# A delta-rule layer: the triangular inverse formed for both batches together, and the solve done with one product a head

## The edit

- B is no longer multiplied with the strict upper mask, and its scaling moves from VectorE (`make_B`) to ScalarE (`scale_B`); the constant mask goes.
- The levels of the inverse are done for both batches at once, in one bank: on VectorE half as many operations, each twice as wide; on TensorE the same number of small products.
- The inverse is carried from 64 to all 128 tokens by `half_W` and `half_X`, eight 64x64 products each, with a copy on ScalarE behind each.
- The solve is one full product a head; `solve_half`, `below_half`, `solve_rest` and VectorE's `subtract_below` go, and u is scaled in one operation a head instead of two halves.
- The order of the operations on TensorE, ScalarE and VectorE is new, that of the taps as well. The number of taps is the same.

```diff
         Yq, Xq, Wq = (sb(n, P, NB, H, Q) for n in ("Yq", "Xq", "Wq"))
+        YW = sb("YW", P, NB, H, HP)
...
         cell = [bank(f"cell{b}") for b in range(NB)]
+        inv = cell[0]
...
-            def inverse_W(s, l, b):
+            def inverse_W(s, l):
                 if l == 0:
-                    e.wait_ge(*aT_done.upto(s, b))
+                    e.wait_ge(*B_done.upto(s))
+                    e.wait_ge(*aT_done.upto(s, 0))
                 else:
-                    e.wait_ge(*Y_done[b].upto(s, l - 1))
-                for h in range(H):
+                    e.wait_ge(*Y_done.upto(s, l - 1))
+                for j in range(NB * H):
+                    b, h = divmod(j, H)
                     if l < NL:
                         k, n = LEVELS[l], Q // 2
                         for r in range(4):
                             yv = Yq[rows(r), b, h, :] if l else cst[rows(r), C_IDQ:C_IDQ + Q]
-                            i = e.matmul(cell[b][rows(r), h * n:(h + 1) * n].rearrange("p (n k) -> p n k", k=k),
+                            i = e.matmul(inv[rows(r), j * n:(j + 1) * n].rearrange("p (n k) -> p n k", k=k),
                                          Bm[rows(r), b, h * P + r * Q:h * P + (r + 1) * Q], even(yv, k), start=True, stop=True)
                     else:
                         for r in (0, 2):
-                            i = e.matmul(cell[b][rows(r + 1), h * Q:(h + 1) * Q],
+                            i = e.matmul(inv[rows(r + 1), j * Q:(j + 1) * Q],
                                          Bm[rows(r), b, h * P + (r + 1) * Q:h * P + (r + 2) * Q], Yq[rows(r), b, h, :],
                                          start=True, stop=True)
-                i.then_inc(W_mm[b].sem, 1)
-
-            def inverse_Z(s, l, b):
-                e.wait_ge(*Y_turned[b].upto(s, l - 1))
+                i.then_inc(W_mm.sem, 1)
+
+            def inverse_Z(s, l):
+                e.wait_ge(*Y_turned.upto(s, l - 1))
                 if l < NL:
-                    e.wait_ge(*W_done[b].upto(s, l))
+                    e.wait_ge(*W_done.upto(s, l))
                 else:
-                    e.wait_ge(*Wo_done[b].upto(s))
-                w = Wq[:, b, :, :].rearrange("p h q -> p (h q)")
-                for h in range(H):
+                    e.wait_ge(*Wo_done.upto(s))
+                w = Wq[:, :, :, :].rearrange("p b h q -> p (b h q)")
+                for j in range(NB * H):
+                    b, h = divmod(j, H)
                     if l < NL:
                         n = Q // 2
                         for r in range(4):
-                            i = e.matmul(cell[b][rows(r), P + h * n:P + (h + 1) * n], Xq[rows(r), b, h, :],
-                                         w[rows(r), h * n:(h + 1) * n], start=True, stop=True)
+                            i = e.matmul(inv[rows(r), W + j * n:W + (j + 1) * n], Xq[rows(r), b, h, :],
+                                         w[rows(r), j * n:(j + 1) * n], start=True, stop=True)
                     else:
+                        z = slice(W + j * Q, W + (j + 1) * Q)
                         for r in (0, 2):
-                            i = e.matmul(cell[b][rows(r), P + h * Q:P + (h + 1) * Q], Wq[rows(r + 1), b, h, :],
-                                         Xq[rows(r + 1), b, h, :], start=True, stop=True)
-                i.then_inc(Z_mm[b].sem, 1)
+                            i = e.matmul(inv[rows(r), z], Wq[rows(r + 1), b, h, :], Xq[rows(r + 1), b, h, :],
+                                         start=True, stop=True)
+                        i = e.matmul(inv[rows(1), z], Xq[rows(1), b, h, :], Wq[rows(1), b, h, :], start=True, stop=True)
+                i.then_inc(Z_mm.sem, 1)
+
+            def half_W(s):
+
+                e.wait_ge(*X_done.upto(s))
+                e.wait_ge(*X_spread.upto(s))
+                for j in range(NB * H):
+                    b, h = divmod(j, H)
+                    i = e.matmul(inv[HP:P, j * HP:(j + 1) * HP], Bm[0:HP, b, h * P + HP:(h + 1) * P], YW[0:HP, b, h, :],
+                                 start=True, stop=True)
+                i.then_inc(Wh_mm.sem, 1)
+
+            def half_X(s):
+                e.wait_ge(*Wh_done.upto(s))
+                for j in range(NB * H):
+                    b, h = divmod(j, H)
+                    i = e.matmul(inv[0:HP, j * HP:(j + 1) * HP], YW[HP:P, b, h, :], X[HP:P, b, h * P + HP:(h + 1) * P],
+                                 start=True, stop=True)
+                i.then_inc(Xh_mm.sem, 1)
             def key_state(s, b):
-                e.wait_ge(*X_done[b].upto(s))
+                e.wait_ge(*(X_full.upto(s), aT_done.upto(s, 1))[b])
                 if s:
                     e.wait_ge(*S_done.upto(s - 1, b))
                 for h in range(H):
                     i = e.matmul(cell[b][:, hs(h)], kT[:, h, hs(b)], S[:, b, hs(h)], start=True, stop=True)
-                i.then_inc(kS_mm.sem, 1)
-
-            def solve_half(s, b):
-                e.wait_ge(*y_done.upto(s, b))
-                e.wait_ge(*X_spread[b].upto(s))
-                e.wait_ge(*X_done[b].upto(s))
-                for h in range(H):
-                    i = e.matmul(cell[b][:, hs(h)], X[0:HP, b, hs(h)], y[0:HP, b, hs(h)], start=True, stop=True)
-                i.then_inc(half_mm.sem, 1)
-
-            def below_half(s, b):
-                e.wait_ge(*half_done.upto(s, b))
-                if b:
-                    e.wait_ge(*Bu_done.upto(s, b - 1))
-                else:
-                    e.wait_ge(*tok_done.upto(s))
-                for h in range(H):
-                    i = e.matmul(turn[:, hs(h)], Bm[0:HP, b, hs(h)], y[0:HP, b, hs(h)], start=True, stop=True)
-                i.then_inc(Bu_mm.sem, 1)
-
-            def solve_rest(s, b):
-                e.wait_ge(*Bu_done.upto(s, b))
-                e.wait_ge(*half_u.upto(s, b))
-                for h in range(H):
-                    i = e.matmul(cell[b][:, hs(h)], X[HP:P, b, hs(h)], y[HP:P, b, hs(h)], start=True, stop=True)
-                i.then_inc(all_mm.sem, 1)
+                i.then_inc(kS_mm[b].sem, 1)
+
+            def solve(s, b):
+                e.wait_ge(*y_done[b].upto(s))
+                e.wait_ge(*X_full.upto(s))
+                for h in range(H):
+                    i = e.matmul(cell[b][:, hs(h)], X[:, b, hs(h)], y[:, b, hs(h)], start=True, stop=True)
+                i.then_inc(all_mm[b].sem, 1)
...
-                    below_half(i - 2, 1)
+                    half_W(i - 2)
+                    half_X(i - 2)
                 if k:
                     project(i - 1, 3)
                 if c:
-                    solve_rest(i - 2, 1)
+                    solve(i - 2, 1)
+                    key_state(i - 2, 0)
+                    ffn_key(i - 2, 1)
+                    solve(i - 2, 0)
                     outputs(i - 2, 0)
                     outputs(i - 2, 1)
...
+                    inverse_Z(i - 1, 4)
                 if c:
                     attend(i - 2, 1)
                 if k:
-                    inverse_Z(i - 1, 5, 0)
-                    inverse_W(i - 1, 5, 1)
+                    inverse_W(i - 1, 5)
+                    inverse_Z(i - 1, 5)
                     ffn_key(i - 1, 0)
-                    key_state(i - 1, 0)
-                    inverse_Z(i - 1, 5, 1)
-                    ffn_key(i - 1, 1)
-                    solve_half(i - 1, 0)
-                    key_state(i - 1, 1)
-                    below_half(i - 1, 0)
-                    solve_half(i - 1, 1)
-                    solve_rest(i - 1, 0)
...
+            def scale_B(s, b):
+                e.wait_ge(*gram_mm.upto(s, b))
+                e.wait_ge(*gain.upto(s))
+                if s:
+                    e.wait_ge(*Wh_mm.upto(s - 1))
+                for h in range(H):
+                    i = e.activation(Bm[:, b, hs(h)], cell[b][:, hs(h)], ACT.Copy, scale=g[:, b, h:h + 1])
+                i.then_inc(B_done.sem, 1)
...
+
+            def spread_X(s):
+                e.wait_ge(*Y_turned.upto(s))
+                if s:
+                    for done in all_mm:
+                        e.wait_ge(*done.upto(s - 1))
                 for r in range(4):
-                    i = e.copy(quarter(X[:, b, :], r), Xq[rows(r), b, :, :])
-                i.then_inc(X_spread[b].sem, 1)
-
-            def copy_W(s, b):
-                e.wait_ge(*W_mm[b].upto(s))
-                e.wait_ge(*Z_mm[b].upto(s, NL - 2))
-                e.activation(Wq[:, b, :, :].rearrange("p h q -> p (h q)"), cell[b][:, 0:P], ACT.Copy,
-                             scale=-1.0).then_inc(Wo_done[b].sem, 1)
-
-            def join_X(s, b):
-                e.wait_ge(*Z_mm[b].upto(s))
-                if s:
-                    e.wait_ge(*all_mm.upto(s - 1, b))
+                    e.copy(quarter(X, r), each_head(Xq)[rows(r), :, :])
+                for r in range(2):
+                    i = e.copy(each_head(YW)[rows(r), :, r * Q:(r + 1) * Q], each_head(Yq)[rows(r), :, :])
```

(218 more changed lines are left out.)

526 lines of the change are left out of this document (214 added, 312 removed).

## What the kernel has to compute

```python
q, k, v = (short_conv_silu(x @ w, cw) for w, cw in ...)   # 4 taps, causal
beta = sigmoid(x @ Wb); q, k = l2norm(q), l2norm(k)
attn = -(kb @ k.T) * strict_lower        # kb = k * beta
for i in range(1, chunk):                # forward substitution: attn becomes the inverse of (1 + kb k.T)
    attn[i, :i] += attn[i] @ attn[:, :i]
u = (attn + eye) @ v_beta; w = (attn + eye) @ kb
def step(S, x):                          # over the chunks, in order
    u_i = u_i - w_i @ S
    o_i = q_i @ S + (q_i @ k_i.T * incl_lower) @ u_i
    return S + k_i.T @ u_i, o_i
ms = (dwconv(v, 3), dwconv(v, 15), dwconv(v, 31)) -> kernel_mix -> channel_mix
wts = softmax(gelu([x, means of the branches] @ fusion_w1 + b1) @ fusion_w2 + b2)
o = rms_norm(wts0 * ms + wts1 * delta + wts2 * v) @ Wo
out = x + o + sigmoid(xr @ W_r) * (relu(xk @ W_k) ** 2 @ W_v)
```

## Baseline

| quantity | value |
|---|---|
| median of 3 runs | 3913.39 us (3912.69 to 3916.91) |
| profiled execution, its own time | 3917.34 us |
| its span | 3915.5 us, granted clock 0.978 |
| PE busy | 3604.4 us, 92% |
| PEld busy | 2643.5 us, 68% |
| DVE busy | 3677.3 us, 94% |
| ACT busy | 2434.6 us, 62% |
| POOL busy | 341.4 us, 9% |
| largest group: DVE L1376, the taps, x5888 | 2475.2 us, mean 482 ns |

### Profiler output for the unedited kernel

The page is one execution under the profiler, slowest core; times in us unless marked ns, Lnnn a source line. Parts: engine busy times, 40 slices in busy tenths (PEclk is TensorE's granted clock), DMA queues, the critical chain, the costliest instruction groups (busy, mean ns, idle before and its releaser), DMA issues. The chain is left out here.

```text
span 3915.5 us, 96732 instructions
## 1 busy us (share of the span) xinstructions
PE 3604.4 (92%) x36672; PEld 2643.5 (68%) x36672; DVE 3677.3 (94%) x9616; ACT 2434.6 (62%) x8344; POOL 341.4 (9%) x368
## 2 busy tenths in 40 slices
PE   3899999999999999999999999999999999999987
PEld 3676666776676776676776776766676766766754
DVE  4999999999999999999999999999999999999994
ACT  2466666666666666666666666666666666666653
POOL 1000101001101001001001000001010011010000
PEclk8999999999999999999999999999999999999998
DMA  4000000000000000000000000000000000000000
GB/s 135 7 18 18 2 18 18 18 18 18 2 17 18 18 18 8 12 17 18 18 18 2 18 17 18 18 18 2 17 18 18 18 18 2 18 18 18 12 7 11
DMA packets 37543, 68.12 MB, mean 17 GB/s; under 512 B 7276, under 2 KB 7660, under 8 KB 37080
## 3 DMA queue, kind: packets, MB, share of 16 engines
q1 hardware_dynamic: 37080, 61.94, 4.7%
HBM read 45.16 MB, written 16.78 MB: 16 GB/s over the span
## 5 line engine op out<-in xcount | busy, mean ns | idle before, releaser
L1376 DVE SCALAR_TENSOR_TENSOR my<-vT,mw,my 128x256 f32<-128x256 f32 x5888 | 2475.2, 482 | 87.7 <-ACT my L958 79.9
L599 PE MATMUL dense<-xsh,w 128*128 128x256 f32 x2048 | 483.1, 383 | 0.0
L599 PEld LDWEIGHTS dense<-xsh,w 128*128 128x128 f32 x2048 | 370.1, 191 | 66.3 <-issue 0.3
L412 PE MATMUL front<-xsh,wq 128*128 128x256 f32 x1024 | 277.1, 431 | 10.1 <-ACT xsh L762 9.8
L412 PE MATMUL front<-xsh,wk 128*128 128x256 f32 x1024 | 236.8, 384 | 19.0 <-issue 19.0
L628 PE MATMUL dense<-wo,oT 128*128 128x512 f32 x512 | 240.9, 614 | 12.7 <-ACT oT L1059 12.6
L412 PEld LDWEIGHTS front<-xsh,wq 128*128 128x128 f32 x1024 | 216.4, 216 | 49.7 <-ACT xsh L762 13.4
L551 PE MATMUL dense<-xk,wfk 128*128 128x256 f32 x1024 | 240.6, 388 | 0.0
L412 PEld LDWEIGHTS front<-xsh,wk 128*128 128x128 f32 x1024 | 192.6, 191 | 61.9 <-issue 33.7
L412 PE MATMUL front<-xsh,wv 128*128 128x256 f32 x1024 | 231.9, 379 | 0.0
L561 PE MATMUL dense<-wr,xr 128*128 128x512 f32 x512 | 230.3, 592 | 1.3 <-DVE th L1362 1.3
(11 more groups left out here) (173 smaller groups left out, 6867.7 us busy)
## 6 DMA issues: line engine op xcount, KB each, us to landing
xa<-in_x SPq DMA_DIRECT2D x32, 512.0 KB, 4.9
xb<-in_x SPq DMA_DIRECT2D x32, 512.0 KB, 3.9
out<-xb SPq DMA_DIRECT2D x32, 512.0 KB, 2.8
w<-in_w SPq DMA_DIRECT2D x1, 2048.0 KB
wq<-in_wq SPq DMA_DIRECT2D x1, 1024.0 KB, 5.9
wk<-in_wk SPq DMA_DIRECT2D x1, 1024.0 KB, 8.3
wv<-in_wv SPq DMA_DIRECT2D x1, 1024.0 KB, 7.0
wr<-in_wrT SPq DMA_DIRECT2D x1, 1024.0 KB
```

Source lines behind the costliest of these rows:

```text
L412: i = e.matmul(by_batch(front[pair % 2][:, c * W:(c + 1) * W]), wt[:, k, hs(c0 + c)], xsh[s % 2][:, k, :, 1:1 + P], start=(k == 0), stop=( ...
L599: e.matmul(by_batch(o), w1[:, k, hs(2 * pair + c)], xsh[s % 2][:, k, :, 1:1 + P], start=(k == 0), stop=False)
L1376: i = e.scalar_tensor_tensor(o, vT[:, c, :, off:off + P], mw[:, col:col + 1], o, ALU.mult, ALU.add)
```

## Measured

The edit saved 2.6% of the run time.

The changed kernel takes 3810.53 us (median of 4 runs, 3810.14 to 3813.7) against 3913.04 us before (4 runs, 3910.45 to 3916.91): a ratio of 0.9739, 95% interval 0.9722 to 0.9756, or 102.5 us less. That is inside the stated range of 3715 to 3860 us, and 40.5 us above the predicted 3770 us.

A forecast was written before the change was run, and what follows sets the result against it. VectorE was taken to bound the kernel, TensorE close behind; after VectorE's 5.7 us relief, TensorE bounds and handoffs make a trip 113.8 us. That is 4.5 us less over 32 trips, 144 us, giving 3770 us, between 3715 and 3860 us.

The forecast's parts named there:

- VectorE bounds the kernel, with TensorE close behind.: In a mid-run trip of about 118.3 us, VectorE is busy 114.6 us and sets the length; TensorE is busy 110.9 us.
- VectorE's relief of 181 us, 5.7 us a trip: VectorE loses B's scaling 69.1, the subtraction between halves 44.3, inverse masks 23, Y updates 23 and transposes 21 us.
- Scaling of B as 69.1 us taken off the bound: Moving the scaling of B from VectorE to ScalarE takes 69.1 us of the whole run off the bounding engine.
- TensorE, relieved by 0 to 2.4 us a trip, takes over as the bound.: TensorE loses half products, 218.5 us, gains full product and carry products, stands at 108.5 to 111 us a trip and bounds.
- ScalarE gains some 2 us a trip and stays off the path.: ScalarE, at 76 us a trip, takes on some 2 us more and still doesn't set the trip's length.
- A slack of 3 to 4 us for handoffs.: With VectorE and TensorE level, handoffs between them take 3 to 4 us a trip, so a trip takes 113.8 us.
- The rival: New serial chain at the trip's head idles TensorE 7 us more, adding 2.5 us a trip, 3993 us; slower: chance 0.09.

## Review

### Why the prediction was right in direction and range, and wrong in its sum

**Main cause.** The kernel gained 102.5 us. A trip at full clock went from 118.01 to 115.00 us, and VectorE's side of it accounts for all of that. Once a trip, between the last tap of one chunk and the first of the next, VectorE has no taps to fill in and waits for the channel mix. Outside this stretch it is busy but for 0.8 us a trip. There its work fell from 102.24 to 100.81 us, mostly by the wider and fewer operations of the inverse and by the subtraction that the single solve saves, and the time from 103.04 to 101.53 us: half of the gain. The other half is the stretch itself, 13.49 us in place of 14.97 us. It is shorter because VectorE now takes up the taps of head 0 first, which ScalarE has ready sooner: the same order of these taps alone in the old kernel also made the stretch 13.5 us.

**What the old order would have allowed.** Neither half was free there. With only the taps of head 0 put first the old kernel took 3912.95 us, ratio 0.9992: VectorE's waits at the masks of the inverse, nearly all for TensorE, rose from 9.5 to 39.1 us. Relieved of 120 us of VectorE's taps and nothing else it gained 49 us, with 38.1 us of waits at the masks and 36.8 us at the subtraction of the state. Relieved also of an estimated 106 us of TensorE's products it gained 35 us; at full clock these two kernels took 116.56 and 116.33 us a trip, so TensorE's lighter load gave 0.2 us, and a lower clock took more. In the changed kernel the masks don't wait for TensorE at all, with or without those taps. What removed that wait stays open: one chain of the inverse for both batches, one solve instead of three stages, TensorE's lighter load and its new order came together, and no run takes the first, the second or the last away alone. TensorE's total idle time is no sign of it: 313.4 us against 311.1 us before.

**"VectorE bounds the kernel, with TensorE close behind."** Half right. Both are on the path, at different places. In the old order, the taps lead to the channel mix, that to four blocks of the hidden layer that run on TensorE without a gap, and those to the masks of the inverse. Starting the taps of head 0 earlier brought nothing there, as said: VectorE waited 1.0 us for TensorE 15 us later. In the changed kernel VectorE has 0.7 us of slack a trip outside the stretch without taps, and the channel mix with ScalarE's work behind it sets the stretch.

**VectorE's relief of 181 us, 5.7 us a trip.** Mis-sized: the busy time fell by 147.4 us, 4.6 us a trip. The prices of single operations held (the wide mask took 275 ns against 283, the wide transpose 434 ns against 432). What failed is that rows were summed. The rows where the change acts fell by 183 us, as forecast, and those of the convolution of v by another 30 us that the forecast didn't have; the rows of all groups fell by 222.6 us, from 3904.2 to 3681.6 us. Against the busy time, 3677.3 and 3529.9 us, these sums are 226.9 us too long before and 151.7 us after, as they count the overlap between groups twice: 75 us of the apparent relief was overlap. An operation's duration overlaps the start of the next by some 80 ns (a subtraction that starts at 2018.37 us and takes 0.68 us is followed by the next operation at 2018.97 us), and 800 operations fewer make some 64 us of that.

**Scaling of B as 69.1 us taken off the bound.** This step failed outright. With the scaling back on VectorE, and all else as changed, the kernel took 3812.17 us in place of 3810.53 us. The scaling lies in the one stretch in which VectorE has no taps and waits for the channel mix anyway (7.0 us on TensorE, and ScalarE's sums behind it); that stretch is 13.5 us long with the scaling on either engine. The same amount of work put between the taps cost 118 us, of which about 72 us is its own time (2.25 us a trip in the trips least slowed by the clock) and the rest goes with a lower clock. The prediction took the average of a trip for every place in it. That the time came out in the stated range owes something to luck: of the 181 us of relief only 1.4 us a trip, some 46 us, lay where it counts, and the 1.5 us a trip by which the stretch got shorter, some 48 us, was no term of the sum.

**"TensorE, relieved by 0 to 2.4 us a trip, takes over as the bound."** Not as said. TensorE's busy time fell by 109 us, 3.1 us a trip at full clock. The products that were priced at 70 to 140 us together (the two of the carry) took 74 us, and the full product 68 us against an estimated 74 us. The rest lies mostly in the small products of the inverse, which the sum left out: their two largest groups were busy 187.5 us in place of 231.6 us, for the same number of products. But taking 16 matmul instructions a trip from its hidden-layer, key and value products made the changed kernel slower, 3829.54 us; at full clock 4.1 us less of TensorE's busy time made a trip 0.1 us shorter. Doing the solve and the carry's first product twice cost 59 us, 1.6 us a trip at full clock for 2.4 us more of busy time. So TensorE's work counts at the head of the trip, and less of it in those dense products brought nothing.

**"ScalarE gains some 2 us a trip and stays off the path."** Wrong in both. It was busy 2419.0 us in place of 2434.6 us, the scaling of B included, as other work of it fell away. And the stretch without taps ends when ScalarE has the first taps ready; in the changed kernel it is busy 13.0 of the 13.5 us there. It isn't what sets the stretch, though: freed of the scaling of B, it waited for the channel mix, and the stretch stayed as long.

**"A slack of 3 to 4 us for handoffs."** VectorE's idle time in a trip at full clock came out at 5.1 us, from 3.5 us. With 109.9 us of VectorE's work a trip, that is the 115.0 us; the forecast had 113.8 us. Four waits for TensorE and ScalarE at the end of the stretch without taps make 3.4 us of it.

**The rival, a new serial chain at the head of the trip (the carry's products and copies, the state product, the solves) that leaves TensorE idle.** It exists but is small: TensorE waits 39.5 us for the copy of u and 28.7 us before the products of the carry, over 32 trips, 2.1 us a trip where the rival needed 7 us. The shorter waits inside the inverse, 49 us in place of 129 us, pay for it, and TensorE's idle time in all stayed the same. With 11 of VectorE's 184 taps left out of the changed kernel (3734.03 us), VectorE waits 24 us in all at the subtraction of the state against 7.4 us, so this is part of what a further relief of VectorE runs into.

### What to carry to other kernels

Price a change by its place in the trip. Work in a stretch in which its engine waits for another anyway is worth nothing to move, and the same work added between back-to-back operations counted in full. Work taken away there counts only until the next wait: 3.7 and 3.9 us less a trip gave 1.5 and 2.3 us. Sum the relief of an engine by the distance between starts, not by durations: here overlap was a third of the apparent relief, 75 of 222.6 us. Before trusting a load argument, take the load out of the old kernel alone: 120 us of VectorE's work gave 49 us there.

### What the runs showed of the hardware

**A lighter TensorE can make a kernel slower by its clock.** The mean granted clock was 0.978 before and 0.980 after. With matmuls left out of the changed kernel it was 0.973, and the kernel took 3829.54 us in place of 3810.53 us. Its trips at full clock took 114.91 us against 115.00 us, and those at 0.96 took 118.09 us, so the loss came with the clock. With matmuls left out of the kernel before it was 0.961, and that kernel was 30 us slower. Where VectorE got 67 us more and TensorE the same work, it was 0.953, and a trip at a clock of 0.96 took 119.47 us in place of 117.25 us. In the changed kernel with fewer taps or a doubled solve, with TensorE idle for less of the run, it was 0.984 and 0.985. The Trainium skill, page "TensorE: Matmul & The Clock Gate", section "What's actually happening", says that the gate has two states, 1.2 and 2.4 GHz, and sets them by how busy the engine has lately been. These traces agree with that only in part. In each of the five changes just named the mean clock fell where TensorE was idle for longer in all, and rose where it was idle for less, against the kernel that was changed. The kernel before with fewer taps, though, had a clock of 0.976 with 265 us of idle time, against 0.978 with 311 us, and with matmuls left out as well 0.970 with 307 us.

**One operation of VectorE stretched beside one of GpSimd.** In the kernel before, the convolution of v took 187.1 us in place of the 157 us of q and k. The view of its line gives the shortest, median and longest duration, and the timeline of a trip shows what ran beside it:

```profile
L1253 DVE SCALAR_TENSOR_TENSOR vT<-raw,cw,vT x384: 450/477/1493, 78.3 to 3753.4; 128x256 f32<-128x256 f32 x192
```

```profile
1968.34 3.44 DVE L1253 SCALAR_TENSOR_TENSOR vT<-raw,cw,vT 128x256 f32<-128x256 f32 x6
...
1968.93 0.83 POOL L344 TENSOR_TENSOR rstd<-vare,cst 128x2 f32<-128x2 f32 x1
```

These six operations take 3.44 us, where the six of the other pair take 2.45 us in the same trip. In the changed order GpSimd's operation starts at 1923.89 us, while VectorE waits, takes 0.70 us, and the longest of the v operations takes 486 ns. The coincidence is all that the traces show; no run moved that operation alone. In the kernel before the slow operation lay in the stretch in which VectorE waits anyway. The Trainium skill, page "Advanced Engine Details and Errata", section "GPSIMD Details", says that GpSimd shares a read and a write interface with VectorE, and that it conflicts with VectorE's instructions in a 2-port mode or with two inputs in SBUF. The v operation has two such inputs.
